# An attention and recurrent block with its batch loops written out as straight code

## What was changed

Each `Fori` over batches, on all engines and in all three stages, becomes a Python loop, so that the program holds every batch as straight code. Operations, their order and the waits stay; the waits compare with constants where they compared with registers. Two conditions that told the first batch from the others by type are rewritten so that they choose the same waits as before.

```diff
 # sync (DMA issue)
-            with sp.Fori(0, B // 2 - 1) as i:
+            for i in range(0, B // 2 - 1):
                 for half in range(2):
...
-            with sp.Fori(1, B - 1) as b:
+            for b in range(1, B - 1):
                 batch_b(b, False, False)
...
-            with sp.Fori(1, B) as t:
+            for t in range(1, B):
 # GpSimd: the same three loops, and
-                if not isinstance(t, int):
+                if not (isinstance(t, int) and t == 0):
                     pool.wait_ge(xh_ready, t)
 # ScalarE
-            with act.Fori(0, B // 2 - 1) as i:
+            for i in range(0, B // 2 - 1):
                 batch_a(i, 0, False)
                 batch_a(i, 1, False)
...
-            with act.Fori(1, B - 1) as b:
+            for b in range(1, B - 1):
...
-            with act.Fori(0, B - 1) as t:
+            for t in range(0, B - 1):
 # TensorE
-            with pe.Fori(1, B // 2 - 1) as i:
+            for i in range(1, B // 2 - 1):
                 batch_a(i, 0, False)
                 batch_a(i, 1, False)
...
-            with pe.Fori(1, B - 1) as b:
+            for b in range(1, B - 1):
                 batch_b(b, False, False)
             batch_b(B - 1, False, True)
...
-            with pe.Fori(0, B - 1) as t:
+            for t in range(0, B - 1):
                 n2 = t * 3 + 2
 # VectorE
-            with dve.Fori(0, B // 2 - 1) as i:
+            for i in range(0, B // 2 - 1):
...
-                if not isinstance(t, int):
+                if not (isinstance(t, int) and t == 0):
                     dve.wait_ge(x2_stored, t * 16)
...
-            with dve.Fori(1, B - 1) as b:
+            for b in range(1, B - 1):
...
-            with dve.Fori(0, B - 1) as t:
+            for t in range(0, B - 1):
```

More of the change, by code:

```diff
@@ L611, in _ @@
                 pool.wait_ge(ones_set[0], n + 1)
-            with pool.Fori(0, B // 2 - 1) as i:
+            for i in range(0, B // 2 - 1):
                 batch_a(i, 0, False)
@@ L678, in _ @@
             batch_b(0, True, False)
-            with pool.Fori(1, B - 1) as b:
+            for b in range(1, B - 1):
                 batch_b(b, False, False)
@@ L685, in _ @@
             wait_phase_b(pool)
-            with pool.Fori(1, B) as t:
+            for t in range(1, B):
                 add_bias(t)
```

## The program it belongs to

```python
x = x + xattn(layernorm(x), ctx)      # x: 8 x 512 x 256, ctx: 8 x 1601 x 128
x = x + ffn(layernorm(x))

# xattn: 16 heads of width 16, fp32
q, k, v = heads(x @ Wq + bq), heads(x @ Wk + bk), heads(x @ Wv + bv)
y = softmax(causal(q @ k.T / 4)) @ v
qc, kc, vc = heads(x @ Wcq + bcq), heads(ctx @ Wck + bck), heads(ctx @ Wcv + bcv)
y = y + softmax(qc @ kc.T / 4) @ vc
return merge(y) @ Wp + bp

# ffn: a recurrence over the 8 batches, each with 512 x 256 rows
def step(c, xt):
    f = sigmoid(xt @ wf.T + c @ uf.T + bf); i = sigmoid(xt @ wi.T + c @ ui.T + bi)
    g = tanh(xt @ wc.T + c @ uc.T + bc)
    return f * c + i * g
c_final = scan(step, in_c, x)
return tanh(x @ wo.T + c_final @ uo.T + bo)
```

## Where the time went without the edit

| | |
|---|---|
| time, median of 3 (lowest to highest) | 2015.47 us (2013.72 to 2020.11) |
| the profiled execution's own time | 2014.06 us |
| its span | 2012.3 us, 38778 instructions |
| granted TensorE clock, mean | 0.971 |
| TensorE (PE) busy | 1944.1 us, 97% |
| VectorE (DVE) busy | 1614.9 us, 80% |
| ScalarE (ACT) busy | 1252.2 us, 62% |
| GpSimd (POOL) busy | 345.0 us, 17% |
| chain that ended last, by engine | PE 92%, DVE 4%, issue 2%, ACT 1% |
| DMA queues of kind "instruction" | 231 packets, 2.71 MB |

### Profiler output for the unedited kernel

How to read it: one execution, slowest core, us unless ns; L and a number is a source line. 1 busy time by engine, 2 the same in 40 slices (tenths; PEclk the granted TensorE clock), 3 DMA queues, 4 the chain that set the end, 5 groups by cost and what they waited for, 6 DMA issues and landing times.

```text
span 2012.3 us, 38778 instructions
## 1 busy us (share of the span) xinstructions
PE 1944.1 (97%) x10784; PEld 729.2 (36%) x10784; DVE 1614.9 (80%) x3635; ACT 1252.2 (62%) x2542; POOL 345.0 (17%) x442
## 2 busy tenths in 40 slices
PE   8999999999999999999999999999999999999995
PEld 5666333333332333233323323332333333355552
DVE  6888989899897999799979988997899899433444
ACT  3444167777776777677767767776777777712222
POOL 6666510111000010000000101110100101111110
PEclk9999689999998999899989999998999999999998
DMA  6999732222222222222222222222222210011113
GB/s 227 332 332 335 284 107 64 64 69 76 77 73 64 73 80 65 66 64 64 64 65 64 64 66 64 69 73 63 74 76 72 86 68 16 4 60 36 42 62 84
DMA packets 122247, 190.66 MB, mean 95 GB/s; under 512 B 17440, under 2 KB 91680, under 8 KB 121760
## 3 DMA queue, kind: packets, MB, share of 16 engines
q1 hardware_dynamic: 119712, 184.27, 29.1%
q0 software_dynamic: 1584, 1.57, 0.5%
q10 hardware_dynamic: 720, 2.11, 0.3%
HBM read 117.28 MB, written 65.88 MB: 91 GB/s over the span
## 4 chain that ended last, share of the span: by engine, by line
PE 92%; DVE 4%; issue 2%; ACT 1%; DMA 0%; DVEq 0%; ACTq 0%; SPq 0%
PE ps L958 25%; PE ps L937 21%; PE ps L980 18%; PE ps L975 5%; PE ps L1086 4%; PE ps L868 4%; PE ps L1094 4%; PE ps L1016 3%; DVE mx_c L1277 2%; PE ps L880 2%; PE ps L863 2%; PE ps L883 1%; PE ps L992 1%; PE ps L985 1%; ACT probs L773 1%
## 5 line engine op out<-in xcount | busy, mean ns | idle before, releaser
L773 ACT ACTIVATE probs<-ps 128x512 f32<-128x512 f32 (+4 forms) x2176 | 1040.8, 570 | 399.9 <-PE ps L937 399.4
L1277 DVE TENSOR_REDUCE mx_c<-ps 128x1 f32<-128x512 f32 x1536 | 956.8, 680 | 101.3 <-PE ps L980 97.2
L980 PE MATMUL ps<-kc_sb,cq_sb 96*128 96x512 bf16 x1536 | 543.2, 391 | 0.6 <-DVE mx_c L1277 0.4
L958 PE MATMUL ps<-probs,v_sb 128*17 128x512 f32 (+4 forms) x4352 | 540.3, 569 | 1.2 <-issue 0.2
L937 PE MATMUL ps<-cq_sb,kc_sb 98*128 98x512 bf16 (+1 forms) x1664 | 540.4, 379 | 0.4 <-issue 0.3
L980 PEld LDWEIGHTS ps<-kc_sb,cq_sb 96*128 96x128 bf16 x1536 | 123.8, 97 | 462.4 <-issue 217.5
L1266 DVE CUSTOM_DVE_ANT_0 ps<-ps,mask_qk 128x128 f32<-128x128 f32 (+3 forms) x512 | 236.3, 518 | 61.6 <-PE ps L975 55.8
L634 POOL TENSOR_SCALAR_AFFINE_SELECT probs<-probs 128x512 f32<-128x512 f32 x128 | 81.6, 637 | 858.2 <-ACT probs L773 858.2
L937 PEld LDWEIGHTS ps<-cq_sb,kc_sb 98*128 98x128 bf16 (+1 forms) x1664 | 161.9, 99 | 182.5 <-ACT probs L773 47.3
L975 PE MATMUL ps<-k_sb,q_sb 96*128 96x128 bf16 (+3 forms) x512 | 137.8, 326 | 13.6 <-DVE mx_s L1266 12.0
L937 PE MATMUL ps<-q_sb,k_sb 98*128 98x256 bf16 (+3 forms) x512 | 127.5, 318 | 13.7 <-issue 13.7
(11 more groups left out here) (96 smaller groups left out, 1422.4 us busy)
## 6 DMA issues: line engine op xcount, KB each, us to landing
kc_sb<-kc_d SPq DMA_DIRECT2D x192, 200.1 KB, 3.1
kc_d<-kc_st SPq DMA_DIRECT2D x16, 1200.8 KB, 6.2
v_d<-v_st SPq DMA_DIRECT2D x8, 2312.0 KB, 11.1
v_sb<-v_d SPq DMA_DIRECT2D x32, 578.0 KB, 4.4
k_sb<-k_d SPq DMA_DIRECT2D x192, 64.0 KB, 2.7
q_sb<-q_d SPq DMA_DIRECT2D x192, 64.0 KB, 2.5
cq_sb<-cq_d SPq DMA_DIRECT2D x192, 64.0 KB, 2.3
ctx_in<-in_ctx_t SPq DMA_DIRECT2D x8, 800.5 KB, 13.0
```

The source lines that it names most:

```text
L773: nc.scalar.activation(buf[0:keys, h, lo:T], ps[0:keys, h, lo:T], ACT.Exp, scale=float(1.0 / np.sqrt(D))).then_inc(probs_ready, 1)
L958: mm = nc.tensor.matmul(ps[32 * h:32 * h + DA, ACC_BANK, lo:T], v_sb[g % 2][0:keys, t, h, :], buf[0:keys, h, lo:T], start=first, stop=last ...
L980: mm = nc.tensor.matmul(bank[:, :], cq_sb[ng][0:ROWS, h, qt * P:(qt + 1) * P], kc_sb[ng][0:ROWS, h, c * BANK:(c + 1) * BANK], start=True, ...
L1277: nc.vector.tensor_reduce(out=mx_c[:, c, qt * G + h:qt * G + h + 1], in_=bank[:, :], op=ALU.max, axis=AX.X).then_inc(used, 1)
```

## A guess before measuring

TensorE, busy 97% of the span, was taken to bound the kernel. From 2015.5 us, 33 us for five attention jumps and 1 us for jumps elsewhere were taken off: about 1982 us, 8 times in 10 between 1974 and 1992 us.

## Measured

Faster: a run takes 1.6% less time than it did.

With all loops written out the kernel took 1984.7 us (1984.4 to 1985.9), against 2015.9 us before: 31.2 us less, a ratio of 0.9844 with a 95% interval of 0.9827 to 0.9861. The forecast was 1982 us, in a range of 1974 to 1992 us.

The account below looks back on a forecast made before the run.

Parts of the forecast that it names:

- The place of the gain: Attention loop, batches 1 to 6: its five jumps back give 33 us; projections and closing stage at most 1 us.
- The price of one jump: Attention loop: 190.9 us from jump to jump less 184.3 us without one, so 6.6 us each, slow clock included.
- the one that was taken as the pattern: Batch 1 of attention, the one body entered without a jump: 187.2 us, or 184.3 us without the pause at its end.
- The 1 us added for jumps elsewhere: Projections and closing stage: other engines' jumps are hidden under busy TensorE, so at most 1 us is gained.
- the step that failed: At the loops, only time TensorE itself loses can be won; five of its attention jumps at 6.6 us give 33 us.
- the strongest way to a slower kernel: Straight program starves for instructions, above all beside the projections' transfers: ten losses of 6.6 us, 2048 us; slower 0.02.

## Afterwards

### Why the prediction was right, and what it missed

- **The place of the gain: right.** The forecast said that the gain is the five jumps back of the attention loop, the returns from the end of one batch to the head of the loop for the next. The six batches of that loop went from 1139.1 to 1107.7 us, 31.4 us less, and the whole kernel from 2015.9 to 1984.7 us, 31.2 us less. The projections and the closing stage gave nothing: with every loop straight but TensorE's attention loop the kernel took 2017.3 us. In the profiled executions the parts outside the six batches even took 1.7 us more.
- **The price of one jump: right in kind, 5% too high.** The forecast was 6.6 us for each, from a batch between two jumps (190.9 us) less a batch entered without one (184.3 us). It was 31.4 / 5 = 6.3 us. The straight batches came out at 1107.7 / 6 = 184.6 us each, 0.3 us over the one that was taken as the pattern. The 1 us added for jumps elsewhere did not come either. The sum, 2015.5 - 33 - 1, is 1981.5 us before rounding, 3.2 us under the measured 1984.7 us; these two terms are 1.6 and 1 us of it.
- **The main cause.** At each jump of the attention loop TensorE stands for 2.6 to 3.0 us, 2.7 us on average, and VectorE for about 3 us. Behind each of TensorE's five stops the granted clock is 0.50 to 0.54, in place of 1.00, for some ten microseconds; from 631 to 640 us of the kernel before, inside the first slow stretch, it is 0.50. Written out, neither the stops nor the slow stretches are there. A pause of 2.1 us with no jump anywhere, put into the straight kernel at the same five places, brought the clock down to 0.52 and the time back to 2014.4 us: 29.7 us for 10.7 us of idle time. With 0.8 us of idle time at each place the clock stayed at 1.00 and the kernel took 1988.5 us, 3.8 us more for 4.1 us of idle time. So more than half of a jump's price, 6.3 us for 2.7 us of standing still, is the slow clock behind it. Length alone does not decide: in the run with the short pauses a stop of 2.69 us at a semaphore wait in batch 0 left the clock at 1.00.
- **Whose jump: the step that failed.** The forecast held that only time that TensorE itself loses at the loops can be won, and priced the jump as TensorE's alone. With TensorE's attention loop alone written out the kernel took 1999.6 us, only half of the gain. VectorE's jump, 3.0 to 3.2 us of standing still, had been hidden beside TensorE's; with TensorE past the boundary it held back a bank of the matmul output memory and stopped TensorE for 2.0 us, with a few microseconds at a lower clock behind it (0.53 from 637 to 641 us). With the attention loops of both written out the kernel took 1979.5 us. The total came out right all the same, though not by this step: it was taken from batch 1, which no engine enters by a jump, and the change wrote out every engine's loop.
- **Instructions: right.** The forecast named as the strongest way to a slower kernel that the long straight program would starve for instructions. No starvation came: the time fell to 1984.7 us. The straight kernel brings in 1.99 MB of instructions against 2.71 MB, and the projections, with the transfer engines 0.90 busy, keep TensorE at 20.00 of 20 us.
- **Why some jumps are free.** TensorE showed no gap at its jumps in the projections and the closing stage, and a jump over a few instructions, put at the five boundaries of the straight kernel, cost nothing (1983.5 us). The branch instruction itself took 3.43 to 3.83 us at the five jumps of attention, and 0.21 to 0.24 us at those of the closing stage and of the small loop. The closing loop brings in no instructions over the queue with the 16 KB packets, and its straight form brings in four; TensorE's attention loop brings in 20 packets more than its straight form, four for each jump. TensorE's long branches and these 20 packets come together and go together; that a branch waits for them was not isolated by a run. The bodies also differ in length: from one jump to the next TensorE loads weights 1168 times in attention and 88 times in the closing stage. One engine speaks against the length of the body as the whole reason: ScalarE, with some 600 instructions in its attention body, went on 0.42 us after its branch, where VectorE, with some 720, took 2.8 to 3.1 us. The branch at the attention loop's end, where no jump is taken, took 0.08 us.

### What to carry to other kernels

In a kernel bound by TensorE, look for idle time put down to issue at loop boundaries, and count the microseconds of lower clock behind it as well: here 2.7 us of standing still, with a granted clock of 0.50 to 0.54 for some ten microseconds behind it, cost 6.3 us. A clean price is a batch between two jumps less a batch entered without one. Write out the loops whose jumps show such a stop, on every engine that others wait for at the boundary, and not on one alone; a stop of one engine can be hidden beside that of another (here 1999.6 us with TensorE's loop alone written out, 1979.5 us with VectorE's as well). Loops whose jumps show none may stay.

### What had not been expected of the hardware

- The cost of a stop of TensorE is not proportional to its length: 0.8 us cost about 0.9 us, 2.15 us cost 5.9 us by the times and 6.4 us in the trace. Nor is it fixed by the length: a stop of 2.69 us at a semaphore wait in batch 0 left the clock at 1.00. A wait of 2.23 us for VectorE near the program's end, the same in every kernel, also had the lower clock behind it in some executions and not in others.
- Writing out more than the attention loops of TensorE and VectorE gave nothing; whether it cost a little is open, as 1979.5 and 1984.7 us have ratios with overlapping intervals. In the traces the full change needs 184.45 us from batch 5 to batch 6 and the kernel with those two loops alone 184.20 us. In the tail, the last 16 matmuls of the program, behind that wait of 2.23 us, came partly at half clock in the full change (0.68 granted) and at full clock in the other kernel (1.00); the chain of waits shows 5.42 and 3.73 us for them:

```profile
1955.17 5.42 PE ps L1016 x16
```

```profile
1952.76 3.73 PE ps L1016 x16
```

Which loop of ScalarE, GpSimd or the DMA issuer makes the 0.2 us in a batch, if any does, was not tried.
